# Five early feed-forward blocks in the gate weights' old home, gate weights by row halves, y's root beside the second norm's

## The edit

- `F_EARLY` 4 to 5: five hidden blocks on three row quarters run inside the last group (15 pairs of matmul units instead of 12; the windows take 12 pairs as before, the other 3 pairs stand behind the last n2). A fifth weight slot is added.
- The first four weight slots move to 0 to 16 KB, the home of the gate weights, and are loaded as soon as the last gate matmul is done. `s_x2T` moves to the homes of Wk and Wq, and its transposes wait for these.
- The root for y's norm (Ln and Exp on ScalarE) moves from step B to step C, right before n2's.
- The opening: 30 matmuls on zeros; the gate weights come as two halves by rows, both ahead of x blocks 2 to 5; the gates of blocks 0 and 1 are begun with the first half (`G4`); a block's two gate halves stand together; moments run two blocks ahead. The second group's K comes before the first A. Blocks 2 and 3 get k transposed by DMA instead of on TensorE (`NKT` 4 to 2).
- The down projection's weights load one step later each.

```diff
-NKT = 4
-F_EARLY = 4
+NKT = 2
+F_EARLY = 5
...
-    out += [("ln1", 0), ("ln1", 1)]
+    out += [("ln1", 0), ("ln1", 1), ("warm", 30), ("n1", 0), ("T", 0, 0), ("T", 0, 1)]
+    out += [("n1", 1), ("T", 1, 0), ("T", 1, 1), ("G4",), ("ln1", 2), ("ln1", 3)]
     late = []
-    for hf in range(2):
-        for w in range(NS):
-            if hf == 0:
-                out += [("n1", w), ("T", w, 0), ("T", w, 1)]
-                if w + 2 < NS:
-                    out.append(("ln1", w + 2))
+    for w in range(NS):
+        for hf in range(2):
             out.append(("G", w, hf))
...
+        if w + 2 < NS:
+            out.append(("n1", w + 2))
+            if w + 4 < NS:
+                out.append(("ln1", w + 4))
+            out += [("T", w + 2, 0), ("T", w + 2, 1)]
+    out += late + [("ec", 1)]
+    out += [u for u in p1 if u[0] == "K"]
...
             if g + 1 == NG - 1:
                 i = queue.index(("K", NG - 1, 0))
+                queue[i:i] = [("wgu", hc) for hc in range(F_EARLY)]
+                i = queue.index(("Q", NG - 1, 0))
                 for n in range(8):
                     queue.insert(i + 1 + 2 * n, ("x2t", n))
                 i = queue.index(("V", NW - 3, 0))
                 for n in (8, 9):
-                    queue.insert(i + 2 * (n - 8), ("x2t", n))
-                queue[i:i] = [("wgu", hc) for hc in range(F_EARLY)]
+                    queue.insert(i + 1 + 2 * (n - 8), ("x2t", n))
...
-    s_x2T = at("s_x2T", 16 * D, BF16, 0)
-    s_wgu = [at(f"s_wgu{i}", 2048, BF16, 32 + 4 * i) for i in range(4)]
+    s_x2T = at("s_x2T", 16 * D, BF16, 16)
+    s_wgu = [at(f"s_wgu{i}", 2048, BF16, kb) for i, kb in enumerate((0, 4, 8, 12, 162))]
...
+            if kind == "warm":
+                t.wait_ge(v_m, 1)
+                for _ in range(st[1]):
+                    t.matmul(p_ring[7][:], s_h[0][:, 0:TILE], s_h[0][:], start=True, stop=True)
+            elif kind == "G4":
+                t.wait_ge(w_in["wg0"], 16)
+                t.wait_ge(v_t, 4)
+                for w in range(2):
+                    for hf in range(2):
+                        gates(w, hf, ring(("G", w, hf, 0)), 0, 4)
...
+            elif kind == "C":
+                r = st[1] - 2
+                s.wait_ge(v_yv, r + 1)
+                roots(s_st[2 + r % 2], a_ry)
...
-                s.wait_ge(v_yv, r + 1)
-                roots(s_st[2 + w % 2], a_ry)
...
-                    sy.wait_ge(pe_k, 8 * NG)
+                    sy.wait_ge(pe_q, 8 * (NG - 1))
...
                 if r < 8:
-                    sy.wait_ge(pe_g, 2 * NW)
+                    sy.wait_ge(pe_k, 8 * NG)
                 else:
-                    sy.wait_ge(pe_k, 8 * NG)
+                    sy.wait_ge(pe_q, 8 * (NG - 1))
...
-                out=s_wg[:].rearrange("p (i e) -> p i e", i=8)[:, :, 512 * hf:512 * (hf + 1)],
-                in_=wgT.ap().rearrange("(i p) e -> p i e", p=TILE)[:, :, 512 * hf:512 * (hf + 1)]).then_inc(
+                out=s_wg[:].rearrange("p (i e) -> p i e", i=8)[:, 4 * hf:4 * hf + 4, :],
+                in_=wgT.ap()[512 * hf:512 * (hf + 1), :].rearrange("(i p) e -> p i e", p=TILE)).then_inc(
                     w_in[f"wg{hf}"], 16)
...
                 if hc == 0:
-                    g_.wait_ge(pe_q, 8 * (NG - 1))
+                    g_.wait_ge(pe_g, 2 * NW)
+                    g_.wait_ge(a_S, 2 * NW)
```

More of the change, by code:

```diff
@@ L100, in order @@
                     out.append(("ec", 0))
-            if hf == 1 and w > 2:
+            if w >= 4:
                 out += k0[:2]
                 k0 = k0[2:]
-    out += late[:1] + k0 + late[1:] + [("ec", 1)]
+        if w + 2 < NS:
[5 more added lines that the diff above has]
+    out += [u for u in p1 if u[0] == "K"]
     out += [("KT", 0, 0), ("KT", 0, 1), ("KT", 1, 0), ("KT", 1, 1)]
     out += [u for u in p0 if u[0] == "V"]
[L107 to L112, removed]
+    rest = [u for u in p1 if u[0] == "Q"]
+    out += [("A", 0), ("kt", 2)] + take(rest, 1) + [("ln1", 6), ("n1", 6)] + take(rest, 1)
+    out += [("A", 1), ("kt", 3)] + take(rest, 1) + [("ln1", 7), ("n1", 7)] + take(rest, 1)
+    out += [("V", 2, 0), ("V", 2, 1), ("vs", 2), ("wo",), ("xr", 2), ("xr", 3)]
+    rest += [u for u in p1 if u[0] == "V" and u[1] != 2]
     for j in range(8):
-        out += take(rest, 1) + [("wm", j)] + take(rest, j % 4 != 3)
+        out += take(rest, 1) + [("wm", j)] + take(rest, j % 4 == 3)
         if j in (2, 5):
@@ L160, in order @@
         out += [("F", hc, t4, "g"), ("F", hc, t4, "u")]
-        if t4 == 2 and hc % 2 == 0 and hc // 2 - 2 < 8:
-            out.append(("wd", hc // 2 - 2))
+        if t4 == 2 and hc % 2 == 0 and 3 <= hc // 2 < 11:
+            out.append(("wd", hc // 2 - 3))
     out += [("rs", 0), ("rs", 1)]
@@ L252, in build_program @@
     s_xs = [s_x[0], s_x[1], s_xr[0], s_xr[1], at("s_xs4", D, F32, 170), at("s_xs5", D, F32, 174)]
-    s_x2T = at("s_x2T", 16 * D, BF16, 0)
-    s_wgu = [at(f"s_wgu{i}", 2048, BF16, 32 + 4 * i) for i in range(4)]
-    s_hff = [at(f"s_hff{i}", 2048, BF16, 48 + 4 * i) for i in range(NHC)]
+    s_x2T = at("s_x2T", 16 * D, BF16, 16)
+    s_wgu = [at(f"s_wgu{i}", 2048, BF16, kb) for i, kb in enumerate((0, 4, 8, 12, 162))]
+    hff_kb = [48, 52, 56, 60, 88]
+    hff_kb += [kb for kb in range(48, 144, 4) if kb not in hff_kb]
+    s_hff = [at(f"s_hff{i}", 2048, BF16, hff_kb[i]) for i in range(NHC)]
     s_wd = at("s_wd", NHC * D, BF16, 144)
@@ L275, in build_program @@
     x2t_in = [S(f"x2t_in{i}") for i in range(8)]
-    wgu_in = [S(f"wgu_in{i}") for i in range(4)]
+    wgu_in = [S(f"wgu_in{i}") for i in range(5)]
     wd_in = S("wd_in")
@@ L339, in turned, with st_of, wgu_of @@
         return xt_in[4 * (g % 2) + wl], 16 * (g // 2)
+    def st_of(w):
+        return s_st[w if w < NS else w % 2]
+    def wgu_of(hc):
+        return (hc, 1) if hc < F_EARLY else ((hc - F_EARLY) % 4, (hc - F_EARLY) // 4 + 2)
     def rows_of(w):
@@ L364, in ring, with gates @@
             return b
+        def gates(w, hf, b, j0, j1):
+            g, wl = group_of(w), place(w)
+            for j in range(j0, j1):
+                mm = t.matmul(p_ring[b][:], s_xT[g % 2][:, 512 * j + TILE * wl:512 * j + TILE * (wl + 1)],
+                              s_wg[:, D * j + 512 * hf:D * j + 512 * (hf + 1)],
+                              start=(j == 0), stop=(j == 7))
+            return mm
         for st in steps:
             kind = st[0]
-            if kind == "T":
+            if kind == "warm":
[8 more added lines that the diff above has]
+                        gates(w, hf, ring(("G", w, hf, 0)), 0, 4)
+            elif kind == "T":
                 w, hf = st[1:]
@@ L393, in tensor_program @@
                 g, wl = group_of(w), place(w)
[L394 to L402, removed]
+                if w < 2:
+                    t.wait_ge(w_in["wg1"], 16)
+                    b = bank[(*st, 0)]
+                else:
+                    if w < NS:
+                        t.wait_ge(v_t, 2 * (w + 1))
+                    else:
+                        t.wait_ge(*turned(w))
+                    b = ring((*st, 0))
+                mm = gates(w, hf, b, 4 if w < 2 else 0, 8)
                 mm.then_inc(pe_g, 1)
@@ L531, in tensor_program @@
                 if what == "g" and t4 in (0, 3):
-                    t.wait_ge(wgu_in[hc % 4], 32 * (hc // 4 + 1))
+                    slot, n = wgu_of(hc)
+                    t.wait_ge(wgu_in[slot], 32 * n)
                 if what == "g" and hc == 0:
@@ L538, in tensor_program @@
                 for j in range(8):
-                    mm = t.matmul(p_ring[b][:], s_wgu[hc % 4][:, at_w + TILE * j:at_w + TILE * (j + 1)],
+                    mm = t.matmul(p_ring[b][:], s_wgu[wgu_of(hc)[0]][:, at_w + TILE * j:at_w + TILE * (j + 1)],
                                   s_x2T[:, 4096 * t4 + 512 * j:4096 * t4 + 512 * (j + 1)],
@@ L582, in vector_program @@
                 v.wait_ge(sem, n)
-                if w >= 2:
-                    v.wait_ge(*((v_xn, w - 1) if w < NS + 2 else (a_xn, w - NS - 1)))
-                moments(x, s_st[w % 2], v_s1)
+                if w >= NS:
+                    v.wait_ge(*((v_xn, w - NS + 1) if w < NS + 2 else (a_xn, w - NS - 1)))
+                moments(x, st_of(w), v_s1)
             elif kind == "n1" and st[1] < NS:
                 w = st[1]
-                sm = s_st[w % 2]
+                sm = s_st[w]
                 v.wait_ge(a_r1, w + 1)
@@ L768, in scalar_program @@
                 s.wait_ge(v_s1, w + 1)
-                roots(s_st[w % 2], a_r1)
+                roots(s_st[w], a_r1)
             elif kind == "n1" and st[1] >= NS:
@@ L866, in sync_program @@
                     load_x(w + 2)
+            elif kind == "kt":
+                turn_k(st[1])
             elif kind == "B":
@@ L939, in gpsimd_program @@
             g_.dma_start(
-                out=s_wg[:].rearrange("p (i e) -> p i e", i=8)[:, :, 512 * hf:512 * (hf + 1)],
```

(20 more changed lines are left out.)

## The program it belongs to

```python
x = x + attn(layernorm(x))      # q, k, v = x Wq^T, x Wk^T, x Wv^T ; a = sigmoid(x Wg^T)
# per head:  h = a_t * h + k_t v_t^T ;  y_t = q_t h ;  out = layernorm(y, gamma, beta) Wo^T
x = x + ffn(layernorm(x))       # h = silu(x wg^T) * (x wu^T) ; out = h wd^T ; weights int / 127
```

## Baseline

| what | value |
|---|---|
| median of 3 runs | 929.75 us (927.97 to 934.17) |
| the profiled execution | 933.76 us |
| its span on the slowest core | 932.2 us (cores: 925.1 to 932.2) |
| PE (TensorE) busy | 866.1 us, 93% |
| DVE / ACT / POOL busy | 333.9 / 260.8 / 131.7 us |
| chain that ended last, by engine | PE 77%, DMA 7%, ACT 4%, DVE 4%, issue 4% |

### One profiled run, no edit

One profiled execution on the slowest core, in us unless ns is written; L12 is line 12 of the kernel. 1 busy time (PEld: TensorE's weight loads), 2 busy tenths in 40 slices (PEclk: granted clock), 3 DMA queues, 4 the chain that ended last, 5 costly groups with the idle time before them and its releaser, 6 DMA issues.

```text
span 932.2 us, 16178 instructions; the slowest of 8 cores (925.1 to 932.2 us)
## 1 busy us (share of the span) xinstructions
PE 866.1 (93%) x6080; PEld 409.1 (44%) x6080; DVE 333.9 (36%) x571; ACT 260.8 (28%) x483; POOL 131.7 (14%) x138
## 2 busy tenths in 40 slices
PE   2699999999999989698589999999999999999998
PEld 1364445445444544344234444444444444444443
DVE  3526474764684464356311222122212211111111
ACT  1472058338525712444511111111111110000000
POOL 4200200311113122321031111111110000000000
PEclk9999999999999999999889999999999999999999
DMA  9998344564545294943289644664442002233222
GB/s 210 167 166 135 79 90 106 125 128 112 159 126 114 74 177 103 158 92 92 55 118 142 80 47 59 79 79 57 46 46 24 1 1 91 90 113 113 91 91 91
DMA packets 134428, 91.47 MB, mean 98 GB/s; under 512 B 112976, under 2 KB 115280, under 8 KB 134352
## 3 DMA queue, kind: packets, MB, share of 16 engines
q0 software_dynamic: 60288, 31.70, 27.0%
q1 hardware_dynamic: 74064, 58.73, 24.8%
HBM read 85.40 MB, written 19.40 MB: 112 GB/s over the span
## 4 chain that ended last, share of the span: by engine, by line
PE 77%; DMA 7%; ACT 4%; DVE 4%; issue 4%; SPq 2%; POOL 1%; DVEq 0%; ACTq 0%; POOLq 0%
PE p_r L539 31%; PE p_r L551 18%; PE p_r L435 9%; PE p_r L422 6%; PE p_r L523 6%; PE p_r L400 3%; DMA s_wgu<-wui 3%; DMA s_xr<-xs 2%; PE p_b L400 1%; SPq L909 1%; DVE s_st L563 1%; DMA s_yT<-s_y 1%; PE p_s L491 1%; DVE s_st L685 1%; PE p_b L474 1%
## 5 line engine op out<-in xcount | busy, mean ns | idle before, releaser
L539 PE MATMUL p_r<-s_x2T,s_wgu 128*128 128x512 bf16 x1536 | 335.5, 381 | 20.0 <-DMA s_x2T<-s_a 10.1
L539 PEld LDWEIGHTS p_r<-s_x2T,s_wgu 128*128 128x128 bf16 x1536 | 150.0, 98 | 202.1 <-issue 24.4
L551 PE MATMUL p_r<-s_wd,s_hff 128*128 128x512 bf16 x768 | 165.9, 379 | 1.1 <-DVE s_hff L716 1.1
L716 DVE SCALAR_TENSOR_TENSOR s_hff<-p_r,s_act 128x512 bf16<-128x512 f32 x96 | 66.1, 691 | 273.6 <-PE p_r L539 249.7
L829 ACT ACTIVATE s_act<-p_r 128x512 f32<-128x512 f32 x96 | 57.1, 598 | 242.6 <-PE p_r L539 242.5
L551 PEld LDWEIGHTS p_r<-s_wd,s_hff 128*128 128x128 bf16 x768 | 75.1, 98 | 92.0 <-issue 1.6
L724 DVE TENSOR_TENSOR s_x<-p_r,s_x 128x512 f32<-128x512 f32 x32 | 22.1, 691 | 144.9 <-PE p_r L551 144.9
L994 POOL TENSOR_TENSOR s_xr<-s_xr,s_bw 128x1024 f32<-128x1024 f32 x16 | 34.0, 2126 | 245.8 <-DMA s_xr<-xs 245.7
L422 PE MATMUL p_r<-s_wv,s_xT 128*128 128x512 bf16 x288 | 65.9, 386 | 1.1 <-DVE s_km L608 1.1
L523 PE MATMUL p_r<-s_wo,s_yT 128*128 128x512 bf16 x256 | 59.5, 387 | 7.9 <-ACT s_act L829 4.3
L400 PE MATMUL p_r<-s_wg,s_xT 128*128 128x512 bf16 x240 | 56.4, 387 | 8.0 <-DMA s_wg<-wgT 4.0
(11 more groups left out here) (104 smaller groups left out, 651.8 us busy)
## 6 DMA issues: line engine op xcount, KB each, us to landing
s_xr<-xs SPq DMA_DIRECT2D x16, 512.0 KB, 4.3
x2d<-s_xr SPq DMA_DIRECT2D x16, 512.0 KB, 4.4
s_x<-x2d SPq DMA_DIRECT2D x16, 512.0 KB, 3.3
out<-s_x SPq DMA_DIRECT2D x15, 512.0 KB, 2.6
s_x<-xs SPq DMA_DIRECT2D x14, 512.0 KB, 5.3
s_wgu<-wgi POOLq DMA_DIRECT2D x24, 256.0 KB, 4.6
s_wgu<-wui POOLq DMA_DIRECT2D x24, 256.0 KB, 5.5
s_wd<-wdi POOLq DMA_DIRECT2D x8, 768.0 KB, 9.9
```

The costliest lines, as they stand in the source:

```text
L539: mm = t.matmul(p_ring[b][:], s_wgu[hc % 4][:, at_w + TILE * j:at_w + TILE * (j + 1)], s_x2T[:, 4096 * t4 + 512 * j:4096 * t4 + 512 * (j + ...
L551: mm = t.matmul(p_ring[b][:], s_hff[hc][:, TILE * ts:TILE * (ts + 1)], s_wd[:, D * hc + 512 * hf:D * hc + 512 * (hf + 1)], start=(hc == 0) ...
L716: v.scalar_tensor_tensor(s_hff[hc][:, 512 * t4:512 * (t4 + 1)], p_ring[bank[(*st, 0)]][:], SCL * SCL, s_act[i % 2][:], ALU.mult, ALU.mult) ...
```

## A guess before measuring

The prediction took TensorE (93% busy) to bound the kernel. Its terms, 9.8 + 10 + 4 + 7 = 31 us, less 3 given back, took 28 off 929.75, so 902 us, range 893 to 915.

## On the chip

Faster: a run takes 1.6% less time than it did.

The changed kernel takes 0.9836 of the time before, 95% interval 0.9813 to 0.986: 929.92 us become 914.7 us by that ratio, 15.2 us less. (The plain median of its five runs is 916.27 us; the ratio leaves disturbed executions out, the median does not.) The forecast was 902 us, 28 us less, range 893 to 915.

The account below looks back on a forecast made before the run.

Parts of the forecast that it names:

- The last stall: Behind the last C: the 10.1 us wait for the last transposed rows and 2.3 us of slow matmuls go; 10 off.
- C's waits for a silu: In the last group: with y's root at C, one table load less per window; of 4.3 us waits, 4 off.
- The weights: Feed-forward weights, loaded after the last gates instead of the last Q: four late waits go, all 9.8 us off.
- 3 given back for traffic: Deduction of 3 us from the sum, for weight loads and transposes that now meet the other groups' traffic.
- SyncE's crowded queue: Rival: second norm's transposes crowd SyncE's queue ahead of y's; with late x blocks, time near 940; slower given 0.04.
- The opening: First to last gates, 45 us, half waiting: reordered gates and moments save 5 us, fewer TensorE transposes 2 more.
- late x blocks: In the opening: x blocks 2 to 5 land behind all gate weights and stretch it; part of the slower case, 0.04.
- 24 for the last group: Forecast saving in the last group of the recurrence: late weights 9.8, the last stall 10, C's waits for a silu 4.

## Review

### Why the prediction was half right

**Main cause.** The kernel became 15.2 us faster because TensorE no longer stands still in the last group of the recurrence; two parts of the change did it. With four early blocks instead of five a wait of 8.8 us for the last transposed rows came back and the time rose by 9.1 us; with y's root put back beside the copy of y it rose by 7.3 us. The gain stopped at about half the forecast because the third part, loading the early weights sooner, cost about as much elsewhere as it saved, and because the opening won little.

**The last stall, forecast to save 10 us: right.** The forecast was that three more pairs, 48 matmuls of 0.216 us, cover the way of the last second norm to the feed-forward's input. The wait of 10.1 us and the slow matmuls behind it are gone, and only 0.5 us of waiting for a silu is left.

**C's waits for a silu, forecast to save 4 us: right in kind and, if anything, too small.** A Silu and a Ln/Exp need different tables on ScalarE, and each change of table took 1.28 us; next to the second norm, y's root needs none of its own. The forecast counted one load less in a window; the loads fell by two, from four to two. The Trainium skill, page "ScalarE: Activation LUTs", section "What ACT_TABLE_LOAD costs", gives about 1,283 ns for the load, which the trace confirms, and another 1,380 ns of drain; the traces here show no such gap, as the activation follows 0.01 to 0.02 us after the load. With the root back in its old place 4.5 us of waits for a silu returned, the stretch from the first feed-forward matmul to the end was 5.1 us longer, and the kernel 7.3 (4 to 11 by the two intervals together).

**The weights, forecast to save 9.8 us with 3 given back for traffic: the step that failed.** The waits for weights did go, all of them. But ten loads issued within 9 us, which took 12.8 and 18.8 us to land (medians of the two kinds), kept the DMA engines busy just as y's next transpose was due. It landed after 12.28 us instead of 3.29, C waited 7.0 us for it instead of 2.8, and the 16 matmuls behind that idle time took 6.23 us, 5.30 before and 3.45 where nothing holds them up. The prediction counted what the early loads would relieve and gave the cost a guess of 3 us, without looking which transfer they would meet. The traces put the loss before the first feed-forward matmul at 11.2 us: 8.1 of longer waits for y and 2.8 of slower matmuls behind them make up nearly all of it. With seven eighths of the early bytes left out and everything else in place, the kernel took 905.4 us, 10.3 less. With the loads put back to their late place its ratio to the kernel before was 0.9808, where the changed kernel's is 0.9836: 2.6 us less, give or take about 6 by the two intervals together. So on balance the early load was worth nothing that these runs can show, where the prediction had it at nearly 7.

The Trainium skill, page "DMA: Bandwidth & Descriptors", section "Queues, rings and completion order", says that each DMA engine takes turns between the queues it has work for, a packet at a time. That agrees with a transpose on one queue slowing when another is full; how the turns are taken no run here shows.

**SyncE's crowded queue, the feared way to the other side: real but small.** The fear was that the transposes of the second norm crowd the queue ahead of y's. Taking eight of them off removed C's later wait for y, 3.4 us, and left the longest one, 7.2 us, since that y was issued ahead of them; the kernel took 911.2 us, 5.1 less by the ratio, at the edge of what the runs resolve.

**The opening, forecast to save 7 us: the other step that failed.** The forecast took half of the 45 us between the first and the last gates for waiting; in the trace before TensorE was idle for 9.7 us of them. With the same gate, L and K matmuls done, the opening was 2 us later (67.1 us instead of 65.1), not 5 us earlier; only what follows it brought 2.4 us in the end, and whether that came from fewer TensorE transposes or from K ahead of the first recurrence step was not tested. Both gate halves now go ahead of x, so block 2's moments started at 26.44 instead of 19.35 us. And VectorE, which takes its steps in order, reached the norm of block 4 only behind a copy that waited 5.42 us for ScalarE; TensorE waited 4.8 us for that norm and then ran 8 gate matmuls in 3.62 us instead of 1.89 (granted clock 0.53 over 42 to 49 us). The prediction had named late x blocks as a risk, but read the new order for TensorE alone. With that copy moved behind the last norm, and nothing else, the same matmuls were done at 60.8 us, 4.3 earlier than before the change, and the kernel took 908.6 us, 6.4 less than as changed: most of what was forecast for the opening was lost to one step in the list.

**The sum.** Forecast 24 for the last group, 7 for the opening, 3 given back; by the traces 26, 2.4 and 11.2. That comes to about 17 us, as between the two profiled executions; the ratio gives 15.2. The range, 893 to 915, holds the 914.7 us of the ratio only at its upper edge, so that the time fell inside owes more to the width of the range than to the sum.

### What to carry to other kernels

Moving a load earlier can trade one wait for another if the DMA engines are not idle in the new place: look there for the small transfer that something waits for. Spreading the load around it, rather than issuing it all at once, is the next thing to try; no run here did. When work is reordered for one engine, walk the new list for each of the others too, since a step that waits stops all behind it on its engine. Matmuls that depend on nothing new are best kept for the place where the longest chain through other engines ends.

### What was not expected of the hardware

The issue of a DMA transpose, 1.23 us on SyncE's queue in the undisturbed windows, took 4.40 us while the weight loads ran, and five of them 13.64 us (8.13 before); with seven eighths of the loaded bytes left out they took 1.24 and 7.58. So the load on the DMA engines holds the issuing queue itself. And 30 matmuls on zeros at the start (8.12 us) did little for the gates: after the waits that followed, the first eight took 3.38 us (3.57 without), the next eight 1.89, and after another 4.55 us of waiting eight took 3.38 again. The granted clock in these stretches was 1.00 over 2 to 15 us, 0.54 over 15 to 17, 1.00 over 19 to 21 and 0.57 over 25 to 29.
